# A two-layer sparse graph kernel: projection two tiles ahead of the neighbour search, first gathers into the adjacency's buffers, x of sixteen sorted tiles gathered during the search

## Chip, cores and metric

The kernel runs on one core of one Trainium2 chip. All times are device microseconds (us) of one execution. The engines are PE (TensorE), DVE (VectorE), ACT (ScalarE), POOL (GpSimd) and SP (SyncE, which here only issues transfers).

## What is computed

`x` is 4096 x 512, `adj` is a 4096 x 4096 matrix of zeros and ones, with ones on the diagonal and about four others in a row.

```
h  = relu(layernorm(x))
Wh = h @ W            # 8 heads of 64; e_src, e_dst = two 512 -> 8 products of Wh
att = softmax over the neighbours (adj > 0) of leaky_relu(e_src[n] + e_dst[m])
x  = x + MLP(elu(att @ Wh))          # layer 0, MLP 512-256-128-256-512
h  = relu(layernorm(x))
# layer 1: 10000 node pairs; a score q.k for those pairs that are edges of adj
x  = x + (mean over heads of softmax(scores, 1e-7 on the diagonal)) @ h
```

## The kernel before, in words

The rows are worked in 32 tiles of 128 rows, in three stages.

**Search and projection (to about 289 us).** SP loads x and 2 MB of adjacency for each tile into one of four buffers (`adj_sb`). DVE searches the tile: eight `max_index` over 512 columns each, with the instructions of `neighbours` for the previous tile between them, and the layer norm's statistics (`bn_stats`, `bn_aggr`, reciprocal, shift). ACT and PE normalise, turn and project each tile (`project`); ACT writes rows of 528 numbers (Wh and the two attention terms) to `table0` in memory. After the first 16 tiles and after the last 16, nodes are sorted by degree inside their half (`degrees`, PE's `classes`, `ranks` on DVE); POOL scatters each half's neighbour lists into sorted order (`scatter_records`, 16 indirect DMAs), SP reads them back (`load_records`) and DVE makes gather indices of them (`indices`). POOL also reads adj at the 10000 pairs: ten `pair_group`s of eight indirect DMAs, each followed by a wait for its own landings.

**Layer 0 on sorted tiles (289 to about 697 us).** Sorted tile s has room for caps(s) neighbours: 1, 15, 2, 8, 2, 7, 3, 6, 3, 6, 3, 5, 4, 5, 4, 4 and the same again. POOL's `gather(s)` issues caps(s)+1 indirect DMAs from `table0` into a ring of 26 row slots, and one of x. The ring makes `gather(s)` wait for PE's `aggregate` of an older tile (`AFTER0`): s = 0, 1, 2 wait for none (2+16+3 slots), s = 3 and s = 4 for tile 1, s = 5 and 6 for tile 2, s = 7 for tile 3, s = 8 for tile 4, s = 17 for tile 14, s = 19 for tile 17. For each tile DVE runs `exponents` (softmax input) and `scale` (gathered rows times probabilities), PE `aggregate` and the MLP in groups of four tiles, DVE `elu` and `add_to_x`. POOL scatters the result to `table1` from s = 18 on.

**Layer 1 (697 us to the end).** POOL gathers the rows of the pairs that are edges, PE and DVE make their scores (`hit_att`), POOL scatters them (L1014) and SP loads them back for the softmax; POOL gathers caps(s) rows of `table1` (`gather_late`, same ring, waits `AFTER1`: s = 0 to 3 wait for none, s = 4 for tile 1); PE sums them; DVE adds x; POOL scatters the output (`scatter_out`).

Each engine runs its own program in order; only semaphores tie them. The order of POOL's DMAs is therefore the order of the code.

Of the kernel before, what the change touches and what calls it, by code (L numbers as in the profile page):

```python
# [12 lines left out]
P = 128  # L13
# [15 lines left out]
PG = 8  # L29

# [28 lines left out]

def gathered(s):  # L60

    return sum(16 * (caps(r) + 2) for r in range(s % GSEMS, s + 1, GSEMS))


def gathered_late(s):
    return (sum(16 * (caps(r) + 2) for r in range(s % GSEMS, TILES, GSEMS))
            + sum(16 * caps(r) for r in range(s % GSEMS, s + 1, GSEMS)))
# [58 lines left out]
def gnn_kernel(nc, x, adj, w0, a1, a2, w1t, b1, w2t, b2, w3t, b3, w4t, b4, pairs, wqt, bq, wkt, bk, out):  # L126
# [9 lines left out]
    with ExitStack() as ctx:  # L136
# [79 lines left out]
        folding = carver(BUFS * SEG * SEGP + 2 * 5 * SEG * 8 + KC * D)  # L216
        a_rows = folding([2, D])
        fold_tmp = folding([D])
        stats = [sb(f"stats{u}", [P, 6]) for u in both]
        mean_var = [sb(f"mean_var{u}", [P, 2]) for u in both]  # L220
        ln_scale = [sb(f"ln_scale{u}", [P, 1]) for u in both]
        ln_shift = [sb(f"ln_shift{u}", [P, 1]) for u in both]
        std = [sb(f"std{u}", [P, 1]) for u in both]
# [108 lines left out]
        consts_made = sem("consts_made")  # L332
        start_made = sem("start_made")
# [11 lines left out]
        ln_ready = sem("ln_ready")  # L345
# [6 lines left out]
        var_ready = sem("var_ready")  # L352
# [491 lines left out]
        def _(sp):  # L844
            sp.dma_start(pair_sb[:], pairs.rearrange("(p c) two -> p c two", c=PCOL)).then_inc(pair_in, 16)
            sp.dma_start(w0_sb, w0.rearrange("(k p) n -> p k n", p=P)).then_inc(weights0_in, 16)
            sp.dma_start(a_rows[:, 0, :], a1.partition_broadcast(P)).then_inc(weights0_in, 16)
            sp.dma_start(a_rows[:, 1, :], a2.partition_broadcast(P)).then_inc(weights0_in, 16)
            sp.dma_start(b4_row[:], b4.partition_broadcast(P)).then_inc(weights1_in, 16)

            def load(t):
                b = t % BUFS
                if t >= BUFS:
                    sp.wait_ge(adj_searched, t - BUFS + 1)
                sp.dma_start(x_all[:, t, :], x_rows[t]).then_inc(x_in[b], 16)
                sp.dma_start(adj_sb[b][:, :, 0:SEGW], adj_tiles[t]).then_inc(adj_in[b], 16)
# [5 lines left out]
            for t in range(TILES):  # L862
                load(t)
                if t == 2:
                    sp.wait_ge(dummy_made, 3)
                    sp.dma_start(table0_rows[TILES], dummy).then_inc(dummy_stored, 16)
                if t == 28:
                    load_records(0)
# [38 lines left out]
        def _(pool):  # L907
# [33 lines left out]

            pool.wait_ge(pairs_ready, 1)
            for n in range(PCOL // PG):
                pair_group(n)
            scatter_records(0)

            def gather(s):
# [10 lines left out]
                g.indirect_dma_start(x_all[:, s, :], None, x,  # L958
                                     bass.IndirectOffsetOnAxis(ap=idx_all[:, s, SLOTS:SLOTS + 1], axis=0),
                                     bounds_check=N - 1, oob_is_err=False  # L960
                                     ).then_inc(gath_in[s % GSEMS], 16)
# [47 lines left out]
            for s in range(TILES):  # L1009
                gather_late(s)  # L1010
                if s == 0:
# [16 lines left out]
        def _(act):  # L1028
# [19 lines left out]
            def front(t):  # L1048
                u = t % 2
                act.wait_ge(var_ready, t + 1)  # L1050
                s.activation(std[u][:], mean_var[u][:, 1:2], ACT.Sqrt, bias=eps_col[:, 0:1]).then_inc(std_ready, 1)
                if t >= 1:
                    turn_copy(t - 1)
                act.wait_ge(ln_ready, t + 1)
                if t >= 2:
                    act.wait_ge(h_turned, t - 1)
                s.activation(h_sb[u], x_all[:, t, :], ACT.Relu, bias=ln_shift[u][:, 0:1],  # L1057
                             scale=ln_scale[u][:, 0:1]).then_inc(h_made, 1)
                if t >= 2:
                    copy_table(t - 2)  # L1060

            act.wait_ge(start_made, 1)
            for t in range(TILES):
                front(t)
            turn_copy(TILES - 1)
            copy_table(TILES - 2)
# [96 lines left out]
        def _(pe):  # L1163
# [3 lines left out]
            pe.wait_ge(weights0_in, 48)  # L1167
            pe.wait_ge(fold_ready, 1)
# [13 lines left out]
            def front(t):  # L1182
# [8 lines left out]
                last.then_inc(h_turned, 1)  # L1191

            def classes(n):
                pe.wait_ge(class_ready, n + 1)
                flat = onehot.rearrange("p c t -> p (c t)")
                mm(bank[6][:, 0:NCLASS * GT], before[:], flat, start=True, stop=True)
                mm(bank[7][:, 0:NCLASS * GT], ones[:], flat, start=True, stop=True).then_inc(class_summed, 1)
# [102 lines left out]
        def _(dve):  # L1300
# [19 lines left out]
            v.memset(eps_col[:], EPS).then_inc(start_made, 1)  # L1320
            seq(v.memset(hit_key[:], 0.0))
# [11 lines left out]
            dve.wait_ge(weights0_in, 48)  # L1333
            for k in range(KC):
                for a in range(2):
                    link(v.tensor_tensor(fold_tmp, w0_sb[:, k, :], a_rows[:, a, :], ALU.mult))
                    last = v.tensor_reduce(a_fold[:, k, (1 - a) * HEADS:(2 - a) * HEADS],
                                           fold_tmp.rearrange("p (h d) -> p h d", h=HEADS), X_AXIS, ALU.add)
# [385 lines left out]
```

## Time and profile before

| | |
|---|---|
| median of 3 runs | 978.82 us (978.17 to 981.09) |
| the profiled execution | 980.7 us, its span 978.9 us |
| busy in the span | PE 64%, DVE 64%, POOL 60%, ACT 22% |
| mean granted TensorE clock | 0.831 |

In the rows below a row of a timeline gives start and duration in us, then engine, line, operation, output<-input and count; in brackets the idle time before it on its engine and what ended it ("issue" is time in which the engine waited for nothing that the profile shows). A row of a table of windows gives the stretch, its length, busy time (and instructions) of PE, PE's weight loads, DVE, ACT and POOL, the granted TensorE clock (1.00 is full), the DMA engines' busy share, and GB/s. A row of DMA issues ends with KB each and the median time from issue to landing.

### The profile page before, as it was taken

The page shows a single profiled execution, that of the slowest core. Times are in us where ns is not written, and L with a number is a line of the kernel's source. Part 1 is how long each engine was busy: PE and PEld are TensorE (multiplying, and loading weights), DVE is VectorE, ACT ScalarE, POOL GpSimd, SP SyncE. Part 2 cuts the span into 40 slices and gives each one's busy share as a digit, 9 for nine tenths or more (in the row PEclk, how much of TensorE's full clock was granted, in tenths as well). Part 3 has the DMA queues.
Part 4 walks back from the last instruction along what each step waited for, and adds up shares of the span by engine and source line. Part 5 has one row for each costly group of instructions (what it writes and reads, how often), then busy time and mean ns, then how long its engine had stood idle before and what let it go on. Part 6 is the DMA issues. An engine that isn't in the chain of part 4 may idle for free. (4 is left out here: it accounts for less than half of the span.)

```text
span 978.9 us, 8072 instructions
## 1 busy us (share of the span) xinstructions
PE 623.9 (64%) x2064; PEld 332.0 (34%) x2064; DVE 623.9 (64%) x1682; ACT 217.5 (22%) x392; POOL 583.0 (60%) x571
## 2 busy tenths in 40 slices
PE   0688787578760416888284868787328676477763
PEld 0344444234430305555152445442103232132321
DVE  6999999999971429878365687776052444424331
ACT  0223222122220012323231433344110111101110
POOL 5654565450017777776727777723357777777773
PEclk9987878788885658999687999999568988788888
DMA  9999999799428298776717777722435666646663
GB/s 296 360 358 365 363 342 320 231 341 354 179 67 252 43 244 278 207 208 178 203 56 207 209 200 207 205 89 95 151 114 147 190 194 193 177 141 191 185 179 107
DMA packets 96596, 206.10 MB, mean 211 GB/s; under 512 B 22696, under 2 KB 24485, under 8 KB 96546
## 3 DMA queue, kind: packets, MB, share of 16 engines
q0 software_dynamic: 39008, 110.48, 38.8%
q1 hardware_dynamic: 52930, 86.41, 27.5%
q10 hardware_dynamic: 4608, 8.65, 2.3%
q8 instruction: 19, 0.31, 0.1%
q14 instruction: 31, 0.25, 0.1%
HBM read 184.42 MB, written 28.37 MB: 217 GB/s over the span
## 5 line engine op out<-in xcount | busy, mean ns | idle before, releaser
L955 POOL DMA_INDIRECT arena<-table,idx_all x188 | 188.9, 1005 | 152.8 <-DMA table<-arena 74.7
L1288 PE MATMUL bank<-arena 128*128 128x512 f32 x312 | 162.7, 681 | 92.6 <-DMA arena<-table,idx_all 70.4
L999 POOL DMA_INDIRECT arena<-table,idx_all x156 | 157.5, 1009 | 49.7 <-issue 44.8
L1176 PE MATMUL bank<-arena 128*128 128x512 f32 x256 | 154.6, 760 | 44.6 <-ACT arena L1036 44.6
L1374 DVE FIND_INDEX8 arena<-ones,arena 128x8 uint32<-128x520 f32 x256 | 177.5, 694 | 0.0
L930 POOL DMA_INDIRECT pair_adj<-in_adj_dram,pair_idx x80 | 102.3, 1278 | 85.5 <-DMA pair_adj<-in_adj_dram,pair_idx 50.4
L1213 PE MATMUL bank<-ident,arena 128*128 128x128 f32 x752 | 96.4, 289 | 87.3 <-DVE arena L1482 87.3
L1288 PEld LDWEIGHTS bank<-arena 128*128 128x128 f32 x312 | 66.2, 218 | 189.2 <-issue 155.2
L1213 PEld LDWEIGHTS bank<-ident,arena 128*128 128x128 f32 x752 | 90.1, 150 | 107.4 <-DVE arena L1482 101.0
L1658 DVE TENSOR_TENSOR bank<-bank,x_all 128x512 f32<-128x512 f32 x32 | 22.3, 697 | 146.6 <-PE bank L1288 146.5
L1246 PE MATMUL bank<-mlp_w,arena 128*128 128x512 f32 x128 | 71.6, 690 | 56.3 <-DVE x_all L1500 54.7
L1482 DVE TENSOR_TENSOR arena<-arena,bank 128x2048 f32<-128x2048 f32 (+8 forms) x32 | 105.2, 3287 | 1.1
L1176 PEld LDWEIGHTS bank<-arena 128*128 128x128 f32 x256 | 59.5, 244 | 120.7 <-issue 68.0
L1466 DVE TENSOR_TENSOR score_e<-arena 128x32 f32<-128x32 f32 (+8 forms) x32 | 6.7, 208 | 118.6 <-DMA x_all<-in_x_dram,idx_all 118.6
L1146 ACT ACTIVATE arena<-x_all,own_shift,own_scale 128x512 f32<-128x512 f32 x32 | 25.8, 809 | 175.2 <-DVE arena L1660 172.0
L1224 PE MATMUL bank<-arena,mlp_w 128*128 128x512 f32 x128 | 59.9, 612 | 0.0
L1057 ACT ACTIVATE arena<-x_all,ln_shift,ln_scale 128x512 f32<-128x512 f32 x32 | 26.0, 813 | 150.6 <-DVE ln_shift L1387 150.6
L965 POOL DMA_INDIRECT table<-arena,idx_all x32 | 31.8, 995 | 43.0 <-ACT arena L1112 36.3
L1246 PEld LDWEIGHTS bank<-mlp_w,arena 128*128 128x128 f32 x128 | 24.8, 213 | 82.5 <-issue 79.3
L1190 PE MATMUL bank<-ident,arena 128*128 128x128 f32 x128 | 21.3, 290 | 41.1 <-ACT arena L1057 41.1
L1005 POOL DMA_INDIRECT out_dram<-arena,idx_all x32 | 32.5, 1016 | 16.0 <-issue 8.8
L1074 ACT ACTIVATE prob<-score_e 128x32 f32<-128x32 f32 (+8 forms) x32 | 7.7, 240 | 142.8 <-DVE score_e L1470 142.7
(202 smaller groups left out, 783.8 us busy)
## 6 DMA issues: line engine op xcount, KB each, us to landing
arena<-in_adj_dram SPq DMA_DIRECT2D x32, 2048.0 KB, 11.7
table<-arena ACTq DMA_DIRECT2D x32, 264.0 KB, 6.6
x_all<-in_x_dram SPq DMA_DIRECT2D x32, 256.0 KB, 5.7
arena<-table,idx_all POOLq DMA_INDIRECT x344, 3.7
score_dram<-zeros SPq DMA_DIRECT2D x8, 256.0 KB, 16.8
score_in<-score_dram SPq DMA_DIRECT2D x8, 256.0 KB, 3.7
pair_adj<-in_adj_dram,pair_idx POOLq DMA_INDIRECT x80, 6.2
arena<-in_w_dram SPq DMA_DIRECT2D x1, 1024.0 KB, 5.4
```

The lines of the kernel that those rows point to most:

```text
L930: g.indirect_dma_start(pair_adj[:, c:c + 1], None, adj_flat, bass.IndirectOffsetOnAxis(ap=pair_idx[:, c:c + 1], axis=0), bounds_check=N * ...
L955: g.indirect_dma_start(ring[:, at + k, :], None, table0, bass.IndirectOffsetOnAxis(ap=idx_all[:, s, column:column + 1], axis=0), bounds_ch ...
L965: g.indirect_dma_start(table1, bass.IndirectOffsetOnAxis(ap=idx_all[:, s, SLOTS:SLOTS + 1], axis=0), h2_sb[s % QUAD], None, bounds_check=N ...
L999: g.indirect_dma_start(ring[:, RING1[s] + k, 0:D], None, table1, bass.IndirectOffsetOnAxis(ap=idx_all[:, s, k:k + 1], axis=0), bounds_chec ...
L1005: g.indirect_dma_start(out, bass.IndirectOffsetOnAxis(ap=idx_all[:, s, SLOTS:SLOTS + 1], axis=0), out_sb[s % 3], None, bounds_check=N - 1, ...
L1176: mm(bank[2 + u][:], hT[u][:, k, :], w0_sb[:, k, :], start=(k == 0), stop=(k == KC - 1))
L1213: last = mm(bank[q][:, c * P:(c + 1) * P], ring[:, at + k, c * P:(c + 1) * P], ident[:], is_transpose=True, start=(k == 0), stop=(k == k1 ...
L1224: last = mm(bank[2 + u][:], w1_sb[:, k, u * P:(u + 1) * P], encT[b % 2][:, k, :], start=(k == 0), stop=(k == KC - 1))
L1246: last = mm(bank[5 + t % 2][:], z3[:, k, u * P:(u + 1) * P], w4_sb[:, k, :], start=(k == 0), stop=(k == 1))
L1288: last = mm(bank[t % 4][:], edge_diag[t % 2][:, k, :], ring[:, RING1[t] + k, 0:D], start=(k == 0), stop=(k == caps(t) - 1))
L1374: found_at = v.max_index(found[u][:, g, :], ones8[:], adj_sb[b][:, g, :])
L1482: v.tensor_tensor(rows, rows, share.unsqueeze(3).to_broadcast([P, k1, HEADS, DH]), ALU.mult).then_inc(scaled, 1)
```

## The change

1. SP's first loads are in another order: x of tile 0 and tile 0's adjacency in two halves come ahead of the weights; x of tile t+2 is loaded after adjacency t (`load_x`).
2. The layer norm's statistics leave DVE: ACT makes them with two passes over x that also sum (`Copy` and `Square`), two single-column operations and a square root (`spread`), and makes the shift itself. DVE keeps one reciprocal, at the end of the search of tile t-2.
3. The fold of the attention vectors into W (16 instructions on DVE before) is made by PE turning W and multiplying it by a block of a1, a2.
4. POOL: six pair groups, the first half's record scatters, then the other four pair groups, then x of sorted tiles 0 to 15, and then the gathers, of which the first 21 wait only for those adjacency buffers that they overwrite. The second half's record scatters move from behind s = 1 to behind s = 4.
5. DVE: `ranks(1)` moves from ahead of the first `exponents` to behind `exponents(1)`; `indices(1)` from i = 5 to i = 8.
6. Layer 1: the scatter of the pair scores moves from behind `gather_late(0)` to behind `gather_late(3)`.

```diff
+            load_x(0)
+            for n, landed in enumerate((adj_first, adj_in[0])):
+                few = slice(n * SEG // 2, (n + 1) * SEG // 2)
+                sp.dma_start(adj_sb[0][:, few, 0:SEGW], adj_tiles[0][:, few, :]).then_inc(landed, 16)
+            load_x(1)
...
+            for t in range(1, TILES):
                 load(t)
+                if t + 2 < TILES:
+                    load_x(t + 2)
...
             pool.wait_ge(pairs_ready, 1)
-            for n in range(PCOL // PG):
+            for n in range(EARLY_PAIRS):
                 pair_group(n)
             scatter_records(0)
+            for n in range(EARLY_PAIRS, PCOL // PG):
+                pair_group(n)
+            pool.wait_ge(idx_ready, 1)
+            pool.wait_ge(h_made, GT)
+            for s in range(GT):
+                gather_x(s, x_early)
...
+                    if AFTER0[s] < 0:
+                        pool.wait_ge(adj_searched, TILES - BUFS + 1 + ((at + k + 1) * ROW - 1) // (SEG * SEGP))
...
-            pool.wait_ge(adj_searched, TILES)
             pool.wait_ge(h_made, TILES)
             for s in range(TILES):
                 gather(s)
-                if s == 1:
+                if s == 4:
+                    pool.wait_ge(adj_searched, TILES)
                     scatter_records(1)
...
             for s in range(TILES):
                 gather_late(s)
-                if s == 0:
+                if s == 3:
                     pool.wait_ge(hit_att_ready, 1)
...
+            def spread(t):
+                b = t % BUFS
+                act.wait_ge(x_in[b], 16 * (t // BUFS + 1))
+                if t >= 2:
+                    act.wait_ge(h_turned, t - 1)
+                s.activation(h_sb[t % 2], x_all[:, t, :], ACT.Copy, accum_out=x_sum[b][:]).then_inc(ln_seq, 1)
...
             for t in range(TILES):
+                normalise(t)
+                if t + 1 < TILES:
+                    spread(t + 1)
+                if t == 0:
+                    fold()
+                turn_copy(t)
+                if t >= 1:
+                    copy_table(t - 1)
...
             degrees(1)
-            ranks(1)
...
+                if i == 0:
+                    ranks(1)
```

**POOL, from the pairs to the layer-0 gathers.** Each row is one or several like instructions in a row. Before:

```order
L930 DMA pair_adj<-in_adj_dram,pair_idx 125x1 x80
L938 DMA rec_dram<-node,rank_u 4096x17 x16
L955 DMA arena<-table,idx_all 128x528 x2
L958 DMA x_all<-in_x_dram,idx_all 128x512
L955 DMA arena<-table,idx_all 128x528 x16
L958 DMA x_all<-in_x_dram,idx_all 128x512
L938 DMA rec_dram<-node,rank_u 4096x17 x16
L955 DMA arena<-table,idx_all 128x528 x3
```

The same place of the changed kernel:

```order
L961 DMA pair_adj<-in_adj_dram,pair_idx 125x1 x48
L969 DMA rec_dram<-node,rank_u 4096x17 x16
L961 DMA pair_adj<-in_adj_dram,pair_idx 125x1 x32
L974 DMA x_all<-in_x_dram,idx_all 128x512 x16
L1000 DMA arena<-table,idx_all 128x528 x33
L969 DMA rec_dram<-node,rank_u 4096x17 x16
L1000 DMA arena<-table,idx_all 128x528 x61
```

The sixteen x gathers stand ahead of the first table gather, behind 32 of the pair reads; the 33 table gathers are those of s = 0 to 4, and no other work stands between s = 2 and s = 3 any more.

**DVE, at the first two sorted tiles of layer 0** (L1548 to L1552 are `exponents`, L1490 to L1519 `ranks`, L1559 to L1564 `scale`; 128 columns are the 16 slots of s = 1). In the changed kernel:

```order
L1552 TENSOR_TENSOR score_e<-score_e,row_max 128x128
L1490 COPY mlp_w<-bank 128x17x16
L1493 TENSOR_TENSOR mlp_w<-mlp_w 128x17x16 x4
...
L1519 CAST rank_u<-node 128x16
L1559 TENSOR_REDUCE prob_sum<-prob 128x8
L1560 RECIPROCAL prob_inv<-prob_sum 128x8
L1562 TENSOR_TENSOR bank<-prob,prob_inv 128x128
L1564 TENSOR_TENSOR arena<-arena,bank 128x16x512
```

`ranks(1)` now stands between `exponents(1)` and `scale(1)`; before it stood ahead of `exponents(0)`.

**POOL, at the start of layer 1.** Before:

```order
L992 DMA mlp_w<-table,hit_obj 128x512
L999 DMA arena<-table,idx_all 128x512
L1014 DMA score_dram<-hit_att,hit_dst 65536x8
L999 DMA arena<-table,idx_all 128x512 x25
L1005 DMA out_dram<-arena,idx_all 4096x512
L999 DMA arena<-table,idx_all 128x512 x2
```

The changed kernel:

```order
L1035 DMA mlp_w<-table,hit_obj 128x512
L1042 DMA arena<-table,idx_all 128x512 x26
L1057 DMA score_dram<-hit_att,hit_dst 65536x8
L1048 DMA out_dram<-arena,idx_all 4096x512
L1042 DMA arena<-table,idx_all 128x512 x2
```

The score scatter moved behind 25 gathers, directly ahead of the first output scatter.

## Rows read from the trace of the kernel before

**Rows 1.** Windows: a stretch of the search, and one of layer 0

```profile
50.00:100.00 50.00, 40.32 (x136) 21.58 (x136) 48.90 (x183) 15.11 (x35) 23.90 (x19) 0.85 1.07 362
...
400.00:459.00 59.00, 50.08 (x218) 30.54 (x217) 46.11 (x97) 18.37 (x31) 45.29 (x46) 0.94 0.74 203
```

**Rows 2.** Timeline of POOL: seventh pair group, first records, first gather

```profile
119.66 1.27 POOL L930 DMA_INDIRECT pair_adj<-in_adj_dram,pair_idx  x1 [5.78 <-DMA pair_adj<-in_adj_dram,pair_idx]
...
194.08 1.01 POOL L938 DMA_INDIRECT rec_dram<-node,rank_u  x1 [2.79 <-DMA pair_adj<-in_adj_dram,pair_idx]
...
213.43 0.97 POOL L938 DMA_INDIRECT rec_dram<-node,rank_u  x1 [0.30 <-issue]
289.08 1.05 POOL L955 DMA_INDIRECT arena<-table,idx_all  x1 [74.68 <-DMA table<-arena]
```

**Rows 3.** The pair reads' line, all 80: landing times

```profile
DMA to landing us min/median/max: 2.7/6.2/7.2
```

**Rows 4.** Timeline of SP: x loads of tiles 29 and 30

```profile
231.09 0.33 SPq L855 DMA_DIRECT2D x_all<-in_x_dram  x1
...
238.85 0.33 SPq L855 DMA_DIRECT2D x_all<-in_x_dram  x1
```

**Rows 5.** Timeline of DVE at the start of tile 30

```profile
262.04 0.67 DVE L1371 BATCH_NORM_STATS2 stats<-x_all 128x6 f32<-128x512 f32 x1
...
262.63 0.07 DVE L1374 MATCH_VALUE_LOAD arena<-ones,arena 128x8 f32 x1
```

**Rows 6.** Adjacency loads of tiles 3 and 19: issue, and time to landing

```profile
21.76 0.88 SPq L856 DMA_DIRECT2D arena<-in_adj_dram  x1
...
arena<-in_adj_dram SPq DMA_DIRECT2D x1, 2048.0 KB, 16.3
...
144.52 0.55 SPq L856 DMA_DIRECT2D arena<-in_adj_dram  x1
...
arena<-in_adj_dram SPq DMA_DIRECT2D x1, 2048.0 KB, 10.1
```

**Rows 7.** Timeline of DVE: first and last instruction of `ranks(1)`

```profile
286.47 0.44 DVE L1407 COPY mlp_w<-bank 128x272 f32<-128x272 f32 x1 [4.13 <-PE bank L1197]
...
294.18 0.17 DVE L1436 CAST rank_u<-node 128x16 uint32<-128x16 f32 x1
```

**Rows 8.** Timelines: sorted tile 1 through POOL, DVE, PE; then POOL

```profile
313.96 1.00 POOL L958 DMA_INDIRECT x_all<-in_x_dram,idx_all  x1 [0.30 <-issue]
...
317.66 0.29 DVE L1466 TENSOR_TENSOR score_e<-arena 128x128 f32<-128x128 f32 x1 [19.19 <-DMA x_all<-in_x_dram,idx_all]
...
329.12 9.95 PE L1213 MATMUL bank<-ident,arena 128*128 128x128 f32 x64 [28.62 <-DVE arena L1482]
...
341.10 1.00 POOL L955 DMA_INDIRECT arena<-table,idx_all  x1 [0.30 <-issue]
...
359.37 1.00 POOL L955 DMA_INDIRECT arena<-table,idx_all  x1 [0.31 <-issue]
```

**Rows 9.** Timeline of POOL: first gathers of tiles 17 and 19

```profile
462.02 1.00 POOL L955 DMA_INDIRECT arena<-table,idx_all  x1 [2.53 <-PE bank L1213]
...
508.55 1.02 POOL L955 DMA_INDIRECT arena<-table,idx_all  x1 [18.07 <-PE bank L1213]
```

**Rows 10.** Timelines at the start of layer 1

```profile
715.72 1.02 POOL L1014 DMA_INDIRECT score_dram<-hit_att,hit_dst  x1 [14.82 <-DVE hit_att L1613]
...
729.81 2.07 PE L1288 MATMUL bank<-arena 128*128 128x512 f32 x2 [17.28 <-DVE arena L1650]
732.65 0.69 DVE L1660 TENSOR_TENSOR arena<-bank,arena 128x512 f32<-128x512 f32 x1
...
737.60 16.50 PE L1288 MATMUL bank<-arena 128*128 128x512 f32 x34 [5.71 <-DMA arena<-table,idx_all]
...
749.69 1.02 POOL L1005 DMA_INDIRECT out_dram<-arena,idx_all  x1 [0.30 <-issue]
753.18 1.02 POOL L999 DMA_INDIRECT arena<-table,idx_all  x1 [2.46 <-PE bank L1288]
```

More of the change, by code:

```diff
@@ L57, in caps, with loads @@
     return CAPS[s % GT]
+def loads(s):
+    return caps(s) + (1 if s < GT else 2)
 def gathered(s):
-    return sum(16 * (caps(r) + 2) for r in range(s % GSEMS, s + 1, GSEMS))
+    return sum(16 * loads(r) for r in range(s % GSEMS, s + 1, GSEMS))
 def gathered_late(s):
-    return (sum(16 * (caps(r) + 2) for r in range(s % GSEMS, TILES, GSEMS))
+    return (sum(16 * loads(r) for r in range(s % GSEMS, TILES, GSEMS))
             + sum(16 * caps(r) for r in range(s % GSEMS, s + 1, GSEMS)))
@@ L1062, in _, with fold @@
+            def fold():
+                for c in range(KC):
+                    act.wait_ge(w0_turned, c + 1)
+                    s.copy(w0T[:, c, :], bank[4 + c][:]).then_inc(w0T_ready, 1)
+                act.wait_ge(fold_summed, 1)
+                s.copy(a_fold[:].rearrange("p k h -> p (k h)"), bank[6][:, 0:KC * 2 * HEADS]).then_inc(fold_ready, 1)
             act.wait_ge(start_made, 1)
+            spread(0)
             for t in range(TILES):
-                front(t)
-            turn_copy(TILES - 1)
@@ L1166, in _, with fold @@
             pe.wait_ge(consts_made, N_CONSTS)
-            pe.wait_ge(weights0_in, 48)
-            pe.wait_ge(fold_ready, 1)
+            def fold():
+                pe.wait_ge(weights0_in, 48)
+                for c in range(KC):
+                    for k in range(KC):
+                        last = turn(bank[4 + c][:, k * P:(k + 1) * P], w0_sb[:, k, c * P:(c + 1) * P], ident[:])
+                    last.then_inc(w0_turned, 1)
+                pe.wait_ge(a_block_ready, 4)
+                pe.wait_ge(w0T_ready, KC)
+                for k in range(KC):
+                    for c in range(KC):
+                        last = mm(bank[6][:, k * 2 * HEADS:(k + 1) * 2 * HEADS], w0T[:, c, k * P:(k + 1) * P],
+                                  a_block[:, c * 2 * HEADS:(c + 1) * 2 * HEADS], start=(c == 0), stop=(c == KC - 1))
+                last.then_inc(fold_summed, 1)
+                pe.wait_ge(fold_ready, 1)
             def project(t):
@@ L1191, in front @@
                 last.then_inc(h_turned, 1)
+                if t == 0:
+                    fold()
             def classes(n):
@@ L1332, in _ @@
             v.tensor_copy(pair_idx[:], pair_flat[:]).then_inc(pairs_ready, 1)
[L1333 to L1338, printed above, removed]
-                    if (k, a) != (KC - 1, 1):
-                        link(last)
-            last.then_inc(fold_ready, 1)
-            dve.wait_ge(fold_ready, 1)
-            dve.wait_ge(consts_made, N_CONSTS)
-            seq(v.tensor_scalar(node[:, :, SLOTS], self_key[:], -1.0, None, ALU.add))
-            link(v.tensor_scalar(pad_key[:], self_key[:, 0:1], float(N), None, ALU.add))
             def neighbours(t, k):
@@ L1366, in neighbours, with spread @@
                     seq(v.tensor_copy(seg_last[:, t, :], key_any[u][:, :, 7]))
+            def spread(t):
+                b = t % BUFS
+                dve.wait_ge(std_ready, t + 1)
+                if t >= BUFS:
+                    dve.wait_ge(h_made, t - BUFS + 1)
+                v.reciprocal(ln_scale[b][:], std[b][:]).then_inc(scale_ready, 1)
             def front(t):
                 u, b = t % 2, t % BUFS
-                dve.wait_ge(x_in[b], 16 * (t // BUFS + 1))
-                stats_at = seq(v.bn_stats(stats[u][:], x_all[:, t, :]))
-                dve.wait_ge(adj_in[b], 16 * (t // BUFS + 1))
+                dve.wait_ge(adj_first if t == 0 else adj_in[b], 16 * (t // BUFS + 1))
                 for g in range(SEG):
+                    if t == 0 and g == SEG // 2:
+                        dve.wait_ge(adj_in[0], 16)
                     found_at = v.max_index(found[u][:, g, :], ones8[:], adj_sb[b][:, g, :])
```

129 lines of the change are left out of this document (80 added, 49 removed).

## The prediction

> **What bounds the kernel now.** I read three views. The windows [rows 1] show the search with DVE busy 48.90 us of 50 and the DMA engines at a share of 1.07: two limits close together. SP's x loads [rows 4] show the period of a tile: 238.85 - 231.09 = 7.76 us. The adjacency loads [rows 6] tell them apart: tile 3 lands at 21.76 + 16.3 = 38.1 and tile 19 at 144.52 + 10.1 = 154.6, so memory delivers a tile in 116.5 / 16 = 7.28 us while pairs are read beside it, and the time to landing shrinks. DVE sets the period, memory follows 0.5 us behind it.
>
> POOL's timeline [rows 2] shows the second thing: POOL is idle for 74.68 us ahead of its first layer-0 gather at 289.08. From there POOL issues one indirect DMA in about 1.3 us (1.00 busy, 0.30 issue [rows 8, 10]) and waits little: the path from 289 to 697 and from 716 to the end is POOL's queue. Where it stops, the ring of 26 slots is the cause: 18.07 us ahead of s = 19, which must wait until the 15-neighbour tile 17 has been gathered, scaled and summed [rows 9]. The same tile shape is s = 1. It costs nothing there: its last gather starts at 313.96, DVE begins its softmax at 317.66, PE ends its sum at 329.12 + 9.95 = 339.07, and s = 3 starts at 341.10 after mere issue [rows 8], because the sixteen record scatters stand in that gap. So I price the change by POOL's queue: when the gathers start, what waits they meet, what leaves the queue.
>
> **Term 1, the start of the gathers: -4.5 us.** DVE's period: `bn_stats` holds DVE for 262.63 - 262.04 = 0.59 us [rows 5]; with the two small statistics instructions, an estimate of 0.14 together, the period falls from 7.77 to 7.04 us. That is below memory's 7.28 [rows 6], so with pairs in flight the search takes 7.28 and without them 7.04. Start: adjacency 0 lands earlier, but adjacency 1 only some 1.5 us earlier than before (0.5 MB of repeated attention vectors less), about 22.7 us. I place the end of tile 15's search at 131 us (memory: landed 124, plus 7.04), tile 19 four periods and one `degrees` (1.8) later, 160.8; `ranks(0)` takes 7.9 as `ranks(1)` does (286.47 to 294.35 [rows 7]). Records can be scattered from 168.8 instead of 194.08.
>
> But POOL's queue then holds, in a row: sixteen record scatters (213.43 + 1.28 - 194.08 = 20.6 [rows 2]); four pair groups, which took 194.08 - 119.66 = 74.4 before [rows 2]; sixteen x gathers at 1.305 = 20.9. Together 115.9, so the table gathers start at 284.6, against 289.08. The search (ending near 257) and the table (last row about 258) are ready a good 25 us before that, so the waits on single adjacency buffers buy nothing. Bounds: if each group's own landing wait fell to the line's shortest, 2.7 instead of 5.8 [rows 2, 3], 4 x 3.1 = 12.4 less, 272.2; if the search kept its period of 7.77, about 297.
>
> The added work that I cost at nothing: ACT. All its work is 15.11 us in 50 [rows 1], 2.35 a tile; two more passes of 512 columns and two single-column operations can't more than double that, under 4.7 a tile, inside 7.04. If ACT were late, DVE would stop at the reciprocal, and each 1 us a tile would move the gathers by some 19. PE: 40.32 us in 50, 6.27 a tile, also inside, with the fold (32 small matmuls) ahead of tile 0, while adjacency 1 is still landing.
>
> **Term 2, the ring's wait and the moved scatters: +21.6 us.** Let G be the start of the gathers. s = 0 and 1 are 18 gathers: the last one starts at G + 22.2, and DVE's `exponents(1)` at G + 25.9 (3.7 behind, as 317.66 - 313.96 [rows 8]). From there to the end of PE's sum it took 339.07 - 317.66 = 21.4; now `ranks(1)` stands in between, +7.9 less 0.4 in which DVE waited for ACT: 28.9. So tile 1 is done at G + 54.9 and s = 3 starts at G + 55.7, while POOL was through with s = 2 at G + 27.5: 28 us idle. Then s = 3 and 4 (12 gathers, 15.7), and only now the record scatters (20.6): s = 5 at G + 91.9. Before it was 359.37 - 289.08 = 70.3. DVE's `hits_count` also waits longer, for the diagonal that SP loads behind the records, but ends about when s = 5 lands, so I add nothing.
>
> **Term 3, x out of the queue: -14.4 us.** Eleven x gathers of s = 5 to 15, at 1.305. (Those of s = 0 to 4 are in term 2.)
>
> **Term 4, waits that return: +2.6 us.** POOL waits 2.53 ahead of s = 17 [rows 9]; with one x less in front of it, 1.3 more. A second such wait of 1.3 I put where the nat and score-zero writes, now beside tiles 5 to 7, delay landings. Bounds: 0, and 14.4, the whole of term 3, since PE was busy 50.08 us of 59 here [rows 1].
>
> **Term 5, layer 1: +11.4 us.** Let A be the start of `gather_late(0)`. Before, POOL issued one gather, waited 14.82 for `hit_att` and scattered at A + 15.9 (715.72 [rows 10]). Now 26 gathers come first: A + 33.9. The wait is gone, but the scores start 18 us later, and all behind them is serial: the first output row was ready at 732.65 + 0.69, 17.6 behind the scatter, and `scatter_out(0)` is now next in the queue. Then s = 4 waits for tile 1's sum. PE had its diagonal ready when it ended its first two at 731.88 (729.81 + 2.07), but its rows came at 737.60; it ended about 752.4 (0.8 ahead of POOL's restart at 753.18), 14.8 later [rows 10]. Now the rows lie there: 16.2 + 13.8 (the first part at full clock sooner, an estimate) = 30.0, plus 0.8 to POOL's start: A + 64.7. Before: 753.18, A + 53.3. Bounds +8 and +14, by PE's clock in these sums.
>
> **Sum.** -4.5 + 21.6 - 14.4 + 2.6 + 11.4 = +16.7 us. The profiled execution took 980.7 us (span 978.9), 1.9 above the median of 978.82; the difference is what I predict, so 978.8 + 16.7 = **995.5 us**. A difference under 0.3% (3 us) can't be told from none.
>
> One rule of the Trainium skill speaks for a better term 1. The pair reads land after 6.2 us in the median, 2.7 at best [rows 3]. The page DMA: Bandwidth & Descriptors, "Anatomy of one DMA", gives a DMA of few bytes a fixed cost of about 2.0 us. By that rule four groups would take 12.6 + 2.0 each, 58.4 us, the gathers would start at 268.6 and the time would be about 979.5. The trace disagrees while 2 MB loads fill the engines, so my sum uses the 74.4 of the row.
>
> **Rivals.**
> A. Faster: POOL's queue is done when the table is, near 262 (pair landings short, scatters early). Then term 1 is -27 and the time 973. The point is G = 267.9, where term 1 pays the other four (+21.2). Against it: pairs, records and x are 80% issue time that no landing shortens; for it: memory has slack once pairs pause.
> B. Same: the same with landings at their shortest, G = 272.2: term 1 is -16.9, sum +4.3, 983; with term 4 at its lower bound +1.7, within 3 us.
> C. Slower by less: the chain behind s = 3 or behind the scores is shorter (DVE free, PE at full clock): terms 2 and 5 lose 7 together, G gains 2: 986.
> D. Slower by more: the search keeps 7.77, because PE's cycle (turn, copy by ACT, project) is its bound: at half clock it can't hold 7.04. G = 297, sum +29, 1008. For it: a granted clock of 0.85 [rows 1]; against: PE's stops are waits for ACT, which now runs ahead.
>
> **Chances and range.** Forecast (+11 to +22) 0.55; C 0.17; D 0.13; A 0.10; B 0.05. Faster 0.10, same 0.05, slower 0.85. The range drops A and the far half of D: 982 (B) to 1006.
>
> **What would show it.** Right: DVE's tile period 7.0 to 7.3 us; POOL without a pause from the first half's records to the table gathers, the first of them near 285; an idle of some 28 us on POOL ahead of s = 3, released by PE; s = 5 about 92 us behind the first; at layer 1 a POOL wait of about 16 us ahead of the first output scatter and of another 12 ahead of s = 4. Wrong: table gathers before 272, or s = 3 without a wait, or DVE stopping at reciprocals.

## The result, and the profile after

| | before | changed |
|---|---|---|
| median | 978.5 us (978.17 to 981.09, 4 runs) | 1006.41 us (1004.57 to 1006.71, 4 runs) |
| profiled execution, its span | 980.7, 978.9 us | 1006.71, 1004.5 us |
| PE, DVE, POOL, ACT busy | 64, 64, 60, 22% | 62, 59, 58, 28% |

The changed kernel is slower: ratio 1.0275, 95% interval 1.0254 to 1.0297, or +27.9 us. The forecast was 995.5 (+16.7), the range 982 to 1006. The sign and the chain of causes came as forecast; the size was 11 us short, and the time lies 0.4 us above the range.

The changed kernel was timed in this series only, beside 978.5 us for the kernel before. In the series of the experiments below the kernel before took 979.4 to 982.3 us. A difference between an experiment's median and 1006.4 is therefore uncertain by some 3 us; taken from the ratios, the gains of the single moves come out 1 to 4 us larger than the ones given.

From the page of the profile of the changed kernel: the span and busy times, and POOL's table gathers (busy time, mean ns | idle before them). POOL was idle ahead of them for 114.1 us in all, 59.2 of these until a sum of PE.

```profile
span 1004.5 us, 8290 instructions
PE 618.9 (62%) x2112; PEld 338.7 (34%) x2112; DVE 590.4 (59%) x1575; ACT 284.7 (28%) x590; POOL 581.5 (58%) x571
L1000 POOL DMA_INDIRECT arena<-table,idx_all x188 | 188.1, 1001 | 114.1 <-PE bank L1297 59.2
```

The same two windows as [rows 1]. In the search ACT has twice the work and DVE is as full as before. In the second one PE is busy 53.97 us of 59 where it was 50.08: it catches up on tiles that came late.

```profile
50.00:100.00 50.00, 40.48 (x154) 22.48 (x152) 48.79 (x177) 30.37 (x81) 23.90 (x19) 0.93 1.07 363
400.00:459.00 59.00, 53.97 (x253) 34.76 (x252) 52.05 (x112) 18.64 (x34) 43.41 (x44) 0.94 0.79 244
```

SP's adjacency loads follow each other by 7.03 to 7.09 us, where the x loads of [rows 4] were 7.76 apart:

```profile
61.17 0.55 SPq L873 DMA_DIRECT2D arena<-in_adj_dram  x1
68.20 0.55 SPq L873 DMA_DIRECT2D arena<-in_adj_dram  x1
75.29 0.55 SPq L873 DMA_DIRECT2D arena<-in_adj_dram  x1
```

POOL's timeline, the rows that answer to [rows 2, 8, 9]: first record scatter of the first half, three of the four pair groups behind them, the first x gather, the first table gather, s = 3, the second half's records, s = 5, 9, 17 and 19.

```profile
176.48 1.02 POOL L969 DMA_INDIRECT rec_dram<-node,rank_u  x1 [62.71 <-DVE rank_u L1519]
215.22 1.27 POOL L961 DMA_INDIRECT pair_adj<-in_adj_dram,pair_idx  x1 [5.91 <-DMA pair_adj<-in_adj_dram,pair_idx]
233.43 1.27 POOL L961 DMA_INDIRECT pair_adj<-in_adj_dram,pair_idx  x1 [5.92 <-DMA pair_adj<-in_adj_dram,pair_idx]
249.81 1.27 POOL L961 DMA_INDIRECT pair_adj<-in_adj_dram,pair_idx  x1 [4.07 <-issue]
264.47 1.14 POOL L974 DMA_INDIRECT x_all<-in_x_dram,idx_all  x1 [2.30 <-DMA pair_adj<-in_adj_dram,pair_idx]
285.46 0.99 POOL L1000 DMA_INDIRECT arena<-table,idx_all  x1 [0.30 <-issue]
340.69 1.00 POOL L1000 DMA_INDIRECT arena<-table,idx_all  x1 [28.18 <-PE bank L1297]
356.32 1.01 POOL L969 DMA_INDIRECT rec_dram<-node,rank_u  x1 [0.30 <-issue]
376.78 1.04 POOL L1000 DMA_INDIRECT arena<-table,idx_all  x1 [0.30 <-issue]
409.00 0.99 POOL L1000 DMA_INDIRECT arena<-table,idx_all  x1 [2.49 <-PE bank L1297]
472.66 1.00 POOL L1000 DMA_INDIRECT arena<-table,idx_all  x1 [9.25 <-PE bank L1297]
519.17 1.02 POOL L1000 DMA_INDIRECT arena<-table,idx_all  x1 [18.08 <-PE bank L1297]
```

Two things stand out: the idle of 28.18 us ahead of s = 3, which [rows 8] did not have at 341.10, and the wait of [rows 9] ahead of s = 17, which grew from 2.53 to 9.25. DVE and PE show the chain behind the 28.18: `exponents(1)` at 311.26, `ranks(1)` from 312.54 to 320.11, `scale(1)` at 321.18, PE's sum for tiles 1 and 2 from 329.92.

```profile
311.26 0.29 DVE L1548 TENSOR_TENSOR score_e<-arena 128x128 f32<-128x128 f32 x1 [17.67 <-DMA arena<-table,idx_all]
312.54 0.43 DVE L1490 COPY mlp_w<-bank 128x272 f32<-128x272 f32 x1
320.11 0.17 DVE L1519 CAST rank_u<-node 128x16 uint32<-128x16 f32 x1
321.18 8.69 DVE L1564 TENSOR_TENSOR arena<-arena,bank 128x8192 f32<-128x8192 f32 x1
329.92 11.29 PE L1297 MATMUL bank<-ident,arena 128*128 128x128 f32 x76 [34.31 <-DVE arena L1564]
```

Layer 1, the rows that answer to [rows 10], and the last output scatter: the score scatter, then the wait for the first output row, the wait of s = 4 for tile 1's sum, and the end.

```profile
743.96 1.01 POOL L1057 DMA_INDIRECT score_dram<-hit_att,hit_dst  x1 [0.30 <-issue]
761.64 0.99 POOL L1048 DMA_INDIRECT out_dram<-arena,idx_all  x1 [16.67 <-DVE arena L1746]
774.77 1.03 POOL L1042 DMA_INDIRECT arena<-table,idx_all  x1 [12.13 <-PE bank L1372]
992.05 0.97 POOL L1048 DMA_INDIRECT out_dram<-arena,idx_all  x1 [6.30 <-DVE arena L1746]
```

**Where the 25.6 us between the spans lie**, place by place, changed kernel less the kernel before (s = 5 stands for the first gather of sorted tile 5):

| place | later by | what happened up to there |
|---|---|---|
| first table gather | 285.46 - 289.08 = -3.6 | term 1 (forecast -4.5) |
| s = 5 | 376.78 - 359.37 = +17.4 | with term 2 (forecast +17.1) |
| s = 17 | 472.66 - 462.02 = +10.6 | x out of the queue -14.4, so term 4 is +7.6 (forecast +2.6): waits of 2.49 and 9.25, before 1.48 (s = 7) and 2.53 |
| s = 19 | 519.17 - 508.55 = +10.6 | same wait of 18.1 |
| layer 1's s = 4 | 774.77 - 753.18 = +21.6 | first late gather came +10.1 later, so term 5 is +11.5 (forecast +11.4) |
| last output scatter | 992.05 - 970.15 = +21.9 | |
| end of the span | 1004.5 - 978.9 = +25.6 | 12.5 us from that scatter to the end, before 8.7 |

The medians differ by 2.3 us more than the spans; single runs of the kernel before spread over 2.9 us.

### The profile page after: what moved, and what is told of

Same layout as the page of the kernel before. It is cut to its first block and busy times, and to the rows that moved or that the text cites. A ratio compares the mean times of both kernels' runs of the same rounds, so it can differ in the third digit from the quotient of the medians.

```text
span 1004.5 us, 8290 instructions
## 1 busy us (share of the span) xinstructions
PE 618.9 (62%) x2112; PEld 338.7 (34%) x2112; DVE 590.4 (59%) x1575; ACT 284.7 (28%) x590; POOL 581.5 (58%) x571
## 5 line engine op out<-in xcount | busy, mean ns | idle before, releaser
L1000 POOL DMA_INDIRECT arena<-table,idx_all x188 | 188.1, 1001 | 114.1 <-PE bank L1297 59.2
L1372 PE MATMUL bank<-arena 128*128 128x512 f32 x312 | 163.2, 683 | 103.5 <-DMA arena<-table,idx_all 64.2
L1297 PE MATMUL bank<-ident,arena 128*128 128x128 f32 x752 | 96.6, 290 | 113.8 <-DVE arena L1564 113.7
L1256 PE MATMUL bank<-arena 128*128 128x512 f32 x256 | 135.1, 677 | 34.3 <-ACT arena L1079 34.3
L1372 PEld LDWEIGHTS bank<-arena 128*128 128x128 f32 x312 | 66.8, 221 | 199.9 <-issue 141.2
L1564 DVE TENSOR_TENSOR arena<-arena,bank 128x2048 f32<-128x2048 f32 (+8 forms) x32 | 105.2, 3287 | 1.1
L1330 PE MATMUL bank<-mlp_w,arena 128*128 128x512 f32 x128 | 69.3, 671 | 51.4 <-DVE x_all L1583 49.9
L1256 PEld LDWEIGHTS bank<-arena 128*128 128x128 f32 x256 | 52.5, 216 | 97.7 <-issue 55.7
L1548 DVE TENSOR_TENSOR score_e<-arena 128x32 f32<-128x32 f32 (+8 forms) x32 | 6.6, 205 | 128.8 <-DMA arena<-table,idx_all 73.7
L969 POOL DMA_INDIRECT rec_dram<-node,rank_u x32 | 31.2, 975 | 72.2 <-DVE rank_u L1519 62.7
L1308 PE MATMUL bank<-arena,mlp_w 128*128 128x512 f32 x128 | 62.4, 634 | 6.8 <-DVE arena L1572 6.8
L1308 PEld LDWEIGHTS bank<-arena,mlp_w 128*128 128x128 f32 x128 | 26.5, 209 | 41.0 <-issue 41.0
## 6 DMA issues: line engine op xcount, KB each, us to landing
score_dram<-zeros SPq DMA_DIRECT2D x8, 256.0 KB, 15.1
```

Source lines behind the costliest of these rows:

```text
L1000: g.indirect_dma_start(ring[:, at + k, :], None, table0, bass.IndirectOffsetOnAxis(ap=idx_all[:, s, column:column + 1], axis=0), bounds_ch ...
L1256: mm(bank[2 + u][:], hT[u][:, k, :], w0_sb[:, k, :], start=(k == 0), stop=(k == KC - 1))
L1297: last = mm(bank[q][:, c * P:(c + 1) * P], ring[:, at + k, c * P:(c + 1) * P], ident[:], is_transpose=True, start=(k == 0), stop=(k == k1 ...
L1308: last = mm(bank[2 + u][:], w1_sb[:, k, u * P:(u + 1) * P], encT[b % 2][:, k, :], start=(k == 0), stop=(k == KC - 1))
L1330: last = mm(bank[5 + t % 2][:], z3[:, k, u * P:(u + 1) * P], w4_sb[:, k, :], start=(k == 0), stop=(k == 1))
L1372: last = mm(bank[t % 4][:], edge_diag[t % 2][:, k, :], ring[:, RING1[t] + k, 0:D], start=(k == 0), stop=(k == caps(t) - 1))
```

## The experiments

"Changed kernel" is the base unless another is named.

### The two moves that cost: scores (term 5), ranks and records (term 2)

**The score scatter back at s = 0.**

```diff
-                if s == 3:
+                if s == 0:
                     pool.wait_ge(hit_att_ready, 1)
```

> The changed kernel, with the scatter of the pair scores back behind gather_late(0) instead of gather_late(3), nothing else. Queue theory (the time is set by what POOL's queue does and waits for, term 5 of the prediction): POOL waits some 15 us for hit_att again, but s = 4 starts 11.5 us earlier, 1006.4 - 11.5 = 995. Rival (the loss is made in the search and the statistics on ACT, and what POOL does later is covered): no change, 1006 within 3 us.

Measured 994.86 us (992.1 to 998.25), ratio to the kernel before 1.0138 (1.0107 to 1.0169), 11.5 below the changed kernel (its span, 990.0, is 14.5 below). POOL's timeline of this version shows the old wait back. The one ahead of the first output scatter is gone, the one ahead of s = 4 is down from 12.13 to 2.75 (before the change 2.46):

```profile
725.51 1.02 POOL L1057 DMA_INDIRECT score_dram<-hit_att,hit_dst  x1 [15.48 <-DVE hit_att L1699]
763.41 1.02 POOL L1042 DMA_INDIRECT arena<-table,idx_all  x1 [2.75 <-PE bank L1372]
```

Term 5 stands: the two waits here, 15.48 and 2.75, make 18.2 us against 28.8 in the changed kernel.

**The same move alone on the kernel before** (`if s == 0:` made `if s == 3:`).

> The kernel before, with only the scatter of the pair scores moved behind gather_late(3): this part of the change alone. Queue theory: + 11.5 us, 990. Rival: what it costs depends on the rest of the change (in the kernel before it takes a wait of 14.8 us out of POOL's queue): 978 or 964.

Measured 997.35 us (992.88 to 1000.76), ratio 1.0142 (1.0096 to 1.0188), +13.9 by the ratio and +15.1 by the medians (982.26 before), above the forecast +11.5. POOL's timeline shows layer 1's two waits as in the changed kernel:

```profile
755.78 0.99 POOL L1005 DMA_INDIRECT out_dram<-arena,idx_all  x1 [16.46 <-DVE arena L1660]
769.13 1.04 POOL L999 DMA_INDIRECT arena<-table,idx_all  x1 [12.36 <-PE bank L1288]
```

The s = 4 gather came 67.7 us behind the first gather of the edge pairs (at 701.43), 56.0 before: +11.7. The span ends 12.4 us behind its last output scatter, before 8.7, +3.7 more. The two make 15.4, so the move costs more than term 5 counted (the last section comes back to the 3.7).

**`ranks(1)` back ahead of the first `exponents`.**

```diff
             degrees(1)
+            ranks(1)
...
-                if i == 0:
-                    ranks(1)
```

> The changed kernel with ranks(1) back ahead of exponents(0). DVE is idle there, so it costs nothing in that place. Queue theory: the chain behind tile 1 is 7.9 us shorter, POOL's idle ahead of s = 3 falls from 28.2 to 20.3 us, 1006.4 - 7.9 = 998.5. Rival: DVE's order does not matter since record scatters need the ranks only behind s = 4: 1006.

Measured 997.48 us (995.48 to 1005.62), ratio 1.0172 (1.0117 to 1.0227), -8.9. The wait ahead of s = 3 is 19.89, 8.3 shorter, about `ranks(1)`'s length (7.9 by [rows 7]). The four runs lie far apart here; the wait is the firmer evidence:

```profile
334.32 1.00 POOL L1000 DMA_INDIRECT arena<-table,idx_all  x1 [19.89 <-PE bank L1297]
```

**The second half's record scatters behind s = 2**, into the idle time.

```diff
-                if s == 4:
+                if s == 2:
                     pool.wait_ge(adj_searched, TILES)
```

> The changed kernel with the second half's record scatters behind s = 2 instead of s = 4, ranks(1) left behind exponents(1). Queue theory: the 20.5 us of scatters go into the 28.2 us hole, though they must wait for the ranks (G + 35, G being the first table gather), so they end near G + 56 and s = 3 starts then: s = 5 at G + 71 instead of G + 91, 1006.4 - 20 = 986.5. Rival (hole and scatters don't exchange one for one, since the landings and the writes behind the records then meet the 9 gathers of s = 3, as in the kernel before): only 12 to 15 us, 992 to 994.

Measured 986.97 us (984.07 to 987.28), ratio 1.0043 (1.0021 to 1.0064), -19.4. The scatters start after 8.91 us of idle, since they need the rank that `ranks(1)` makes late, and there is no idle over 1.4 us ahead of s = 3:

```profile
319.80 1.01 POOL L969 DMA_INDIRECT rec_dram<-node,rank_u  x1 [8.91 <-DVE rank_u L1519]
```

**Both.**

> The changed kernel with ranks(1) back ahead of exponents(0) and the second half's record scatters behind s = 2. Queue theory: table gathers start as in the changed kernel (285.5), s = 0 to 2 and the scatters fill POOL to G + 48, tile 1's sum ends at G + 47, so the idle ahead of s = 3 is gone and s = 5 starts at G + 63.7 instead of G + 91.3: 1006.4 - 27.6 = 979, as the kernel before. It is less than the sum of the two alone only by what the ranks held up the scatters. Rival: the two gains are the same gain, 986 as with the scatters alone.

Measured 977.31 us (974.2 to 979.13, 10 runs), ratio 0.9949 (0.9928 to 0.997); the kernel before took 982.26 in the runs of that comparison. No idle is left between the first table gather (283.47) and s = 7 (6.09 ahead of it). The two undo 8.9 + 19.4 = 28.3 alone and 29.1 together. Here s = 5 starts at G + 63.6 (347.10; G is the first table gather), in the changed kernel at G + 91.3, so up to s = 5 the pair costs 27.7. The forecast of 21.6 for term 2 is not too small beside that: it is net of the five x gathers of s = 0 to 4 (6.5 us), and 21.6 + 6.5 = 28.1.

### The start of the gathers (term 1)

**Nine pair groups ahead of the first half's records, one behind.**

```diff
-EARLY_PAIRS = 6
+EARLY_PAIRS = 9
```

> The changed kernel with nine pair groups ahead of the first half's records instead of six. POOL idles 62.7 us there, and a group takes 18.2. Queue theory: 50 us leave the queue between the records and the table gathers, which then start when the table is stored (about 262 instead of 285.5): 1006.4 - 23 = 983, and the last 21 gathers wait for adjacency buffers for the first time. Rival 1 (term 1 is not on the path because DVE or PE is late in layer 0): 1006. Rival 2: the ninth group ends behind ranks(0) and holds the records up by a few us: 985 to 988.

Measured 980.03 us (974.94 to 983.57, 10 runs), ratio 0.9967 (0.9945 to 0.9989), -26.4. The record scatters start 2.9 us later than in the changed kernel, and the gathers 23.9 earlier:

```profile
179.41 1.01 POOL L969 DMA_INDIRECT rec_dram<-node,rank_u  x1 [11.19 <-DVE rank_u L1519]
230.15 1.02 POOL L974 DMA_INDIRECT x_all<-in_x_dram,idx_all  x1 [17.85 <-issue]
261.59 1.00 POOL L1000 DMA_INDIRECT arena<-table,idx_all  x1 [10.86 <-DMA table<-arena]
315.64 1.00 POOL L1000 DMA_INDIRECT arena<-table,idx_all  x1 [26.92 <-PE bank L1297]
```

The first of the changed kernel's POOL rows explains it: POOL stood idle 62.71 us ahead of the records, with pairs left to read. Here the x gathers wait 17.85 us, until DVE has written the first half's indices (229.11 us), and behind them POOL waits again. With the queue no longer full, the table is the bound (261.59, released by its last rows), and rival A's mechanism is there; in the changed kernel it wasn't. The chain to s = 3 is as long as ever: 315.64 - 261.59 = 54.1.

### Why term 4 was 7.6 and not 2.6

In the changed kernel, the natural-order lists (`nat_dram`, 288 KB in rows of 72 bytes), the diagonal and the zeros follow the records, and so fall on tiles 5 to 7. The view of DMA issues from 376 to 400 us (count, KB each, median us to landing):

```profile
score_dram<-zeros SPq DMA_DIRECT2D x8, 256.0 KB, 15.1
arena<-table,idx_all POOLq DMA_INDIRECT x18, 8.9
nat_dram<-node SPq DMA_DIRECT2D x1, 288.0 KB, 16.7
```

A gather lands in 3.7 to 3.8 us in quiet stretches. DVE waits for the diagonal and then for the gathers, PE stands 19.52 us, and the mean granted clock from 376 to 409 us is 0.58 (1.00 is 2.4 GHz). PE starts again at its lower level (1.2 GHz): the clock is 0.50 from 387 to 402 us. DVE's two waits and PE's:

```profile
384.17 0.18 DVE L1615 TENSOR_REDUCE flag_f<-diag 128x1 f32<-128x32 f32 x1 [18.38 <-DMA diag<-in_adj_dram]
396.38 0.26 DVE L1548 TENSOR_TENSOR score_e<-arena 128x64 f32<-128x64 f32 x1 [8.53 <-DMA arena<-table,idx_all]
387.90 2.82 PE L1297 MATMUL bank<-ident,arena 128*128 128x128 f32 x12 [19.52 <-DVE arena L1564]
```

**The zeros written early**, during the search.

```diff
+            sp.wait_ge(consts_made, N_CONSTS)
+            for n in range(8):
+                sp.dma_start(score_dram...[n], zeros[:]).then_inc(score_zeroed, 16)
             sp.wait_ge(rank_ready, GROUPS)
```

> The changed kernel with the eight writes of zeros for the scores issued by SP during the search's end, ahead of its wait for the ranks, instead of behind the records. It asks what the missed 5 us of term 4 are (waits of 2.49 us ahead of s = 9 and 9.25 ahead of s = 17). If they are the zeros' 2 MB in front of the gathers of tiles 5 to 7 (their landing is 8.9 us instead of 3.7): both waits shrink together by some 4 to 6, 1001. If PE can't keep up in tiles 5 to 15 by itself: the wait at s = 9 goes, that at s = 17 grows by as much, 1006.

Measured 1006.35 us (1003.79 to 1007.12), ratio 1.024 (1.0198 to 1.0282): no gain that can be told from none. The gathers in the same stretch still land after 9.2 us, the lists' write still takes 18.4, and the waits ahead of s = 9 and s = 17 are 4.93 and 8.34, together no shorter than before the move. So the 2 MB of zeros is not the cause.

**The diagonal and the lists moved to the end of `ranks(1)`**, into the idle time ahead of s = 3.

```diff
             sp.wait_ge(rank_ready, GROUPS)
+            sp.dma_start(diag[:], ...).then_inc(diag_in, 16)
+            sp.dma_start(nat_tiles, node[:]).then_inc(nat_stored, 16)
...
-            sp.dma_start(diag[:], ...).then_inc(diag_in, 16)
-            sp.dma_start(nat_tiles, node[:]).then_inc(nat_stored, 16)
```

> The changed kernel; only the diagonal's load and the write of the neighbour lists in natural order move, from behind the second half's records (378 us) to the moment ranks(1) is done (about 320 us), where POOL is idle ahead of s = 3 and few transfers run. In the changed kernel the lists' write took 16.7 us and the table gathers beside it 8.9 us to land in the median (3.7 elsewhere), DVE waited 18.38 us for the diagonal and PE fell idle in tiles 5 to 7. Theory one (these two small-packet transfers are why term 4 is 7.6 instead of 2.6): gathers of tiles 5 to 7 land after about 4 us, PE is ahead again by tile 14, the wait ahead of s = 17 falls from 9.25 us to about 4, that ahead of s = 9 goes, and the time falls by about 5, to 1001. Theory two (PE's rows are simply late because the chain behind s = 3 has no slack, and PE at 95% busy can't catch up whatever lands): the landings are shorter, the waits and the time stay at 1004 to 1007.

Measured 999.8 us (997.12 to 1001.47), ratio 1.0186 (1.0156 to 1.0216), -6.6. From 376 to 400 us, with the zeros still there:

```profile
score_dram<-zeros SPq DMA_DIRECT2D x8, 256.0 KB, 6.1
arena<-table,idx_all POOLq DMA_INDIRECT x19, 4.5
```

And ahead of s = 17 (none is left ahead of s = 9):

```profile
464.95 1.00 POOL L1000 DMA_INDIRECT arena<-table,idx_all  x1 [4.84 <-PE bank L1297]
```

Theory one stands as far as this goes: the lists' write and the diagonal held the gathers up, and moving them gave 6.6 us back. The two were moved together, so their shares are not told apart. The next experiment shows that they are one of two conditions.

### x out of the queue (term 3)

**The sixteen x gathers back in `gather(s)`** (with the counts and waits that go with them).

```diff
-            pool.wait_ge(idx_ready, 1)
-            pool.wait_ge(h_made, GT)
-            for s in range(GT):
-                gather_x(s, x_early)
...
-                if s >= GT:
+                if True:
                     gather_x(s, ...)
```

> The changed kernel with the sixteen x gathers of sorted tiles 0 to 15 back in gather(s), as before the change; all else stays. It asks what that part of the change is worth. Theory one (POOL's queue): the table gathers start about 20.9 us sooner, near 264 to 266; two x gathers (2.6 us) lengthen the chain to s = 3, whose wait hides the third; thirteen behind it come back (17.0); so -20.9 + 2.6 + 17.0 = -1.3, and the wait ahead of s = 17 shrinks since POOL comes there later against PE: -2 to -7 more. Time 998 to 1005, a little faster than the changed kernel. Rival: taking x out of the queue is worth its full term 3 (14.4 us) and the start is set by the search or the table and not by the x gathers: time 1010 to 1020.

Measured 996.88 us (994.65 to 1000.94), ratio 1.0151 (1.0122 to 1.0179), -9.5, a little below the forecast of theory one. First table gather, s = 3, s = 17:

```profile
263.85 1.03 POOL L996 DMA_INDIRECT arena<-table,idx_all  x1 [2.27 <-DMA pair_adj<-in_adj_dram,pair_idx]
320.65 1.00 POOL L996 DMA_INDIRECT arena<-table,idx_all  x1 [25.79 <-PE bank L1293]
461.21 1.00 POOL L996 DMA_INDIRECT arena<-table,idx_all  x1 [2.86 <-PE bank L1293]
```

The start is 21.6 earlier, the chain to s = 3 1.6 longer, thirteen x gathers come back (17.0) and the waits shrink from 11.7 to 2.9: together -11.8, and s = 17 is 11.4 earlier. So gathering x early made the changed kernel slower by 9.5 us: term 3's 14.4 were paid in term 1 with 20.9.

This run also completes the account of term 4. The lists' write still lies beside tile 5 and those behind it here, from 356 to 380 us, and takes 17.6 us. The gathers in that stretch:

```profile
arena<-table,idx_all POOLq DMA_INDIRECT x14, 10.3
```

They land as late as in the changed kernel, and the mean granted clock from 357 to 390 us is 0.56, yet no wait stands ahead of s = 9 and only 2.86 us ahead of s = 17. In the kernel before, with the write beside tiles 3 and 4 (339 to 360 us), they landed later still:

```profile
arena<-table,idx_all POOLq DMA_INDIRECT x14, 11.1
```

So late landings alone do not make the wait. It takes both: landings held up beside tiles 5 to 7, and a POOL queue that is eleven x gathers shorter and meets PE before it has caught up. Without either one the waits are near the 4.0 us of the kernel before (4.84 with the lists moved, 2.86 with x back).

### The best version, and the same edit in it

**Scores at s = 0, ranks first, records behind s = 2, nine early pair groups, zeros early.**

> The changed kernel with all five moves: ranks(1) first, second records behind s = 2, pair scores behind gather_late(0), nine pair groups early, zeros early. If the gains add (23 to 26 + 27.6 + 11.5 + 0 to 5): 940 to 944, faster than the kernel before. Rival: the gathers start so early that PE and DVE, not POOL, set the pace of layer 0, or the record scatters wait for the search's end (ranks(1) can't be earlier than about 265): 950 to 960.

Measured 943.36 us (940.52 to 943.9), ratio 0.9609 (0.9572 to 0.9647). The single moves (the pair counted as one) had gained 11.5 + 29.1 + 26.4 + 0.1 = 67.1, which would be 939.3; 63.0 came. By the ratios the single gains make some 79 us and the whole 65, so how much of them overlaps stays open between 4 and 14 us.

**That, with the diagonal and the lists early too.**

> The version with all five moves (scores early, ranks first, records behind s = 2, nine early pair groups, zeros early; 943.4 us), and with the diagonal and the natural-order lists moved too, to the end of ranks(1). There POOL is not idle but gathers tiles 0 to 2, so the small-packet write now lies beside those. If tile 1's landings suffer, the ring's chain ahead of s = 3 or 5 grows by what they are late and the time is 943 to 948; if not, the waits of 4.24 and 6.33 us shrink and the time is 937 to 941.

Measured 941.48 us (939.82 to 942.82), ratio 0.959 (0.9563 to 0.9618): the best version, 39.6 us below the kernel before, which took 981.06 in that comparison; but its runs overlap with those of the version ahead of it, and the sixth move isn't shown to help there. POOL's waits ahead of the first table gather and ahead of s = 3:

```profile
260.62 1.00 POOL L1001 DMA_INDIRECT arena<-table,idx_all  x1 [15.12 <-DMA table<-arena]
315.58 1.04 POOL L1001 DMA_INDIRECT arena<-table,idx_all  x1 [7.08 <-PE bank L1298]
```

**That, with the x gathers back in `gather(s)`.**

> The version with all six moves (941.5 us) with the sixteen x gathers of sorted tiles 0 to 15 back in gather(s). The same edit on the changed kernel made it 9.5 us faster, because there the x gathers stood ahead of the first table gather in a full queue. In this version POOL waits 15.12 us for the table behind them, so the queue is not full. Theory (what x early is worth depends on whether POOL would otherwise be idle): the start of the table gathers stays at 260 to 261, set by the table; the sixteen gathers come back behind it (20.9 us), of which the waits ahead of s = 3 and s = 17 (7.08 and 4.61) can hide some; the time rises by 8 to 18, to 950 to 960. Rival (x in the queue is harmless in any order, since PE's waits come first): the time stays within 3 us of 941.5.

Measured 957.7 us (956.68 to 961.69), ratio 0.9775 (0.9747 to 0.9802), +16.2. The start stays where the table sets it:

```profile
260.80 1.03 POOL L997 DMA_INDIRECT arena<-table,idx_all  x1 [49.42 <-DMA table<-arena]
```

One edit, two signs: -9.5 where POOL's queue was full up to the first gather, +16.2 where POOL would be idle there. The rival, that x in the queue is harmless in any order, is out.

## Why the prediction came out as it did

**The bound (right).** POOL's queue set the start and DVE the search: the period fell to 7.04 us, and POOL ran from the records to the gathers with only its pair groups' own waits. "The waits on single adjacency buffers buy nothing" held: the gathers started by mere issue, long after the search.

**Term 1 (right in size, by two misses that cancel).** The first half's record scatters were forecast from 168.8 and came at 176.48. I costed ACT's new work at nothing. That held inside a period, but not at the start: DVE stopped at the reciprocal three times, which the prediction names as a sign of being wrong. The first stop (2.05) cost nothing, as DVE then stood 6.03 us for adjacency 1 (from 23.47 on). The other two, 9.2 us, are on the path:

```profile
27.56 0.21 ACT L1121 COPY a_fold<-bank 128x64 f32<-128x64 f32 x1 [7.16 <-PE bank L1245]
31.35 0.16 DVE L1445 RECIPROCAL ln_scale<-std 128x1 f32<-128x1 f32 x1 [4.22 <-ACT std L1106]
39.91 0.16 DVE L1445 RECIPROCAL ln_scale<-std 128x1 f32<-128x1 f32 x1 [4.94 <-ACT std L1106]
```

The first row shows whose work it was: ACT was not full, it stood 7.16 us until PE had ended the fold of the attention vectors, and made the statistics of tile 2 only behind that. The prediction had placed the fold in the time in which adjacency 1 lands; its last instructions ended at 27.5, 4 us after the landing. For the second stop ACT had waited 3.79 us for PE's turning, which stood behind the first projection. So it was the order at the start, the fold above all, and not the length of ACT's passes. No run moves the fold.

Against that, the four pair groups took 264.47 - 197.0 = 67.5 us instead of 74.4. Their own landing waits were 5.91 and 5.92 beside the adjacency loads, 4.07 for the third, and 2.30 for the last, after the loads (2.27 with x back in the queue). The scatters came 7.7 us late and the groups took 6.9 less: that the size came right is luck. On the page DMA: Bandwidth & Descriptors, "Anatomy of one DMA", the Trainium skill gives one DMA a fixed cost of about 2.0 us. By that rule the four groups would have taken 58.4; the trace comes near it where the DMA engines are free (2.30) and disagrees where they are full (5.9).

**Term 2 (right).** With G the first table gather, s = 3 at G + 55.2 (forecast 55.7), idle 28.18 (28), s = 5 at G + 91.3 (91.9). Ranks first gave back 8.9 and records behind s = 2 gave back 19.4.

**Term 3 (right by its row, wrong as an item of its own).** Eleven gathers left that stretch, but the experiments show that x early must be priced with what it does to term 1, and then it is a loss of 9.5.

**Term 4 (the mis-sized term).** "A second such wait of 1.3 I put where the nat and score-zero writes, now beside tiles 5 to 7, delay landings": +2.6 forecast, +7.6 measured. I named the place and the transfers, and put one short wait for them. What came was an idle of 19.52 us on PE and a mean granted clock of 0.58 behind it. PE was then busy 25.85 us of 27 (445 to 472), and tile 14's sum was late: 9.25 us of wait ahead of s = 17. The moved diagonal and lists gave back 6.6. The term missed the joint effect: the same late landings cost next to nothing with x back in the queue, so what terms 3 and 4 took as two items was one, a shorter queue that meets a PE with no slack. The prediction's own upper bound of 14.4 for term 4 rests on PE's 50.08 busy us of 59, and held.

**Term 5 (right to the second wait, short at the end).** Waits of 16.67 and 12.13 where 16 and 12 were forecast; s = 4 at A + 64.8 (forecast 64.7; A is the start of `gather_late(0)`). The 3.7 us of the tail were in no term.

**The sum.** Missed: +5.0 in term 4, +3.7 in the tail, +0.2 in the rest of the spans, and 2.3 between spans and medians, together 11.2 of the 11.2 between +27.9 and +16.7. The rivals: D gave a time (1008) close to the measured one; that is luck, as its mechanism did not occur: the period is 7.04 and not 7.77. A, B and C did not occur.

## What to carry over

Look for the idle stretches of a queue that issues in order: work taken forward gains only if it lands in one, and costs its full length if it lands ahead of the work that others wait for. The x gathers showed both signs with one edit, and the record scatters gave back 19 us when they moved ahead by two tiles, into an idle of 28 us. When a wait on a ring is priced, follow every engine of the chain that frees the slot, then ask which other transfers the move has put beside the next tiles, and price PE's catching up and not just the late landing.

## What the runs showed of the hardware

- A 288 KB write in 72-byte rows with the 16 KB diagonal slowed the gathers more than 2 MB of zeros did: beside all three the gathers landed after 8.9 us, beside the zeros without the other two after 4.5, and beside those two without the zeros after 9.2 (3.8 in a quiet stretch).
- Once DVE's period was shorter, memory kept up with it: 2 MB of adjacency every 7.04 us beside pair reads, and no wait of DVE for adjacency after 23.47 us. The forecast took 7.28 as memory's pace.
- The time from the last output scatter to the end of the span has two values. It is 8.7 us in the kernel before and in the four versions with the score scatter at s = 0, and 12.4 to 12.5 us in the changed kernel and the eight other versions, all with it at s = 3. No engine is busy in it but for small instruction fetches. The cause is open; only the tie to that edit is shown, in both kernels.
